# Attention passes of a graph network: node work in pairs of tiles, one-hots stored once by the spline pass and loaded

### What is the reference?

```python
for l in range(3):                                   # H = 4 heads of 32
    ht = jnp.einsum('nd,rdo->nro', h, W_rel[l])      # 16 relations
    h_rel = segment_sum(ht[src, etype], dst) + h @ W_loop[l] + b_rel[l]
    z = (h @ W_gat[l]).reshape(n, H, DH)
    el, er = sum(z * attn_l[l], -1), sum(z * attn_r[l], -1)
    e = leaky_relu(el[src] + er[dst], 0.2)
    ex = exp(e - segment_max(e, dst)[dst])
    alpha = ex / segment_sum(ex, dst)[dst]
    h_gat = segment_sum(alpha[:, :, None] * z[src], dst).reshape(n, D) + b_gat[l]
    hc = concatenate([h_rel, h_gat], 1) @ W_fuse + b_fuse
    if l == 0:
        hc = hc * sigmoid(concatenate([hc, tw_mean], 1) @ W_gate + b_gate)
    h = relu(hc)
```

### What was edited?

- The spline pass casts each group's one-hot to bf16 on ScalarE, turns it on TensorE, copies the turned one back on ScalarE and stores both to a DRAM table, 256 KB a group.
- The attention layers build and turn no one-hots. SyncE loads the turned ones and the scores a step ahead of their lookup, and the straight ones behind the flags or after the products that free their buffers; ScalarE casts the straight ones back to fp32. The lookup of the next step moves ahead of the products of groups 0 and 1 of this one, and its PSUM region out of the bank that the exponentials use.
- Node chunks have two tiles (`PAIR`) instead of four, and their parts lie at fixed places over three steps.

```diff
+            if self.halved is not None:
+                dve.wait_ge(self.halved, g - HOTS + 1)
...
+                def turn_hot(g):
+                    pe.wait_ge(halved, g + 1)
+                    if g:
+                        pe.wait_ge(hot_kept, g)
+                    for j in range(TPG):
+                        t = nc.tensor.transpose(ps_hot[:, j, :], hb[:, g % 2, 0, j, :], n.identb[:, :])
+                    t.then_inc(hot_turned, 1)
...
+                                if q not in (0, NG):
+                                    turn_hot(q - 1)
+                            elif kind == "flush":
+                                turn_hot(q)
...
+                def halve_hot(g):
+                    act.wait_ge(e.hot, g + 1)
+                    if g >= 2:
+                        act.wait_ge(hot_stored[g % 2], 16 * (g // 2))
+                    nc.scalar.copy(hb[:, g % 2, 0, :, :], e.oh[:, g % HOTS, :, 0, :]).then_inc(halved, 1)
+
+                def store_hot(g):
+                    act.wait_ge(hot_turned, g + 1)
+                    nc.scalar.copy(hb[:, g % 2, 1, :, :], ps_hot).then_inc(hot_kept, 1)
+                    act.wait_ge(hot_kept, g + 1)
+                    act.wait_ge(halved, g + 1)
+                    act.dma_start(hot_table[g], hb[:, g % 2, :, :, :].rearrange("p a t e -> p (a t e)")).then_inc(hot_stored[g % 2], 16)
...
+    closing = {0: ["gate", "late"], LAYERS - 1: ["out", "late"]}.get(l, [])
+    chains, tiles, splits = ([None] * (n_steps + 1) for _ in range(3))
+    t, waiting, chunks = 0, [], []
+
+    def whole(c):
+        return [(kind, c) for kind in ["take", "den", "fuse"] + closing]
+
+    def tiles_of(c):
+        return [(kind, u) for u in range(c[0], c[0] + c[1]) for kind in ("tile", "split")] if with_tiles else []
+
+    for step in range(1, n_steps):
+        if step >= 2 and chains[step - 2] and with_tiles:
+            waiting += list(range(chains[step - 2][0], sum(chains[step - 2])))
         if waiting:
...
+            tiles[step] = waiting.pop(0)
+            splits[step + 1] = tiles[step]
+        if t + PAIR <= NTABLE and not chains[step - 1] and RING * (step - 1) + 1 >= ready_after((t, PAIR)):
+            chains[step] = (t, PAIR)
+            chunks.append(chains[step])
+            t += PAIR
+    if t < NTABLE:
+        chunks.append((t, NTABLE - t))
+    done, begun = chains[n_steps - 2], chains[n_steps - 1]
+    tail = [("late", done)] if done and closing else []
+    if splits[n_steps] is not None:
+        tail.append(("split", splits[n_steps]))
+    splits[n_steps] = None
+    waiting = [("tile", u) for u in waiting] + (tiles_of(done)[::2] if done else [])
+
+    def with_tile(items):
+        for item in items:
+            tail.append(item)
             if waiting:
...
+                tail.extend([waiting[0], ("split", waiting.pop(0)[1])])
+
+    if begun:
+        with_tile(whole(begun)[2:])
+        waiting += tiles_of(begun)[::2]
+    if t < NTABLE:
+        with_tile(whole(chunks[-1]))
+        waiting += tiles_of(chunks[-1])[::2]
+    while waiting:
+        tail.extend([waiting[0], ("split", waiting.pop(0)[1])])
...
+                def load_scores(st):
+                    for s in range(RING):
+                        g0 = st * RING + s
+                        sp.wait_ge(er_done, g0 + RING + 1)
+                        sp.dma_start(oht[:, s, :, :].rearrange("p t e -> p (t e)"), hot_table[g0, :, TPG * WIN:2 * TPG * WIN]).then_inc(oht_in[s], 16)
+                        base = sp.value_load(n.base[0:1, g0:g0 + 1], min_val=0, max_val=NP - WIN)
+                        sp.dma_start(erw[:, g0 % (2 * RING), :], er_table[bass.ds(base, WIN), :]).then_inc(er_in[g0 % (2 * RING)], 16)
+
+                def load_flags(st):
                     sp.wait_ge(cut, st + 2)
                     sp.dma_start(flags[:, :, :].rearrange("q a e -> q (a e)"), flag_table[st * RING * H:(st + 1) * RING * H, :]).then_inc(flags_in, 16)
-                    for s in range(RING):
-                        g0 = st * RING + s
-                        base = sp.value_load(n.base[0:1, g0:g0 + 1], min_val=0, max_val=NP - WIN)
-                        sp.wait_ge(er_done, g0 + 1)
-                        sp.dma_start(erw[:, g0 % (2 * RING), :], er_table[bass.ds(base, WIN), :]).then_inc(er_in[g0 % (2 * RING)], 16)
+
+                def load_hot(st, s):
+                    g0 = st * RING + s
+                    k = g0 % (2 * RING)
+                    sp.wait_ge(used[k], g0 // (2 * RING) + 1)
+                    sp.dma_start(ohb[:, k, :, :].rearrange("p t e -> p (t e)"), hot_table[g0, :, 0:TPG * WIN]).then_inc(ohb_in[k], 16)
...
-                        load(first)
+                        load_scores(first)
+                        load_flags(first)
+                        for s in range(RING):
+                            load_hot(first, s)
                         for st in range(first, stop):
                             if st + 1 < stop:
-                                load(st + 1)
-                            for kind, q in now(splits, st // 2, st % 2) + now(kinds, st // 2, st % 2):
-                                store(kind, q)
+                                load_scores(st + 1)
+                                load_flags(st + 1)
+                                load_hot(st + 1, 0)
+                                load_hot(st + 1, 1)
+                            for c in now(chains, st // 2, st % 2, 2):
+                                store("late", c)
+                            for t in now(splits, st // 2, st % 2):
+                                store("split", t)
+                            if st + 1 < stop:
+                                load_hot(st + 1, 2)
+                                load_hot(st + 1, 3)
...
-                def turn_hot(i, p, s):
-                    c = 4 * p + s
-                    pe.wait_ge(half_hot, i * 8 + (c + 1))
-                    pe.wait_ge(hot_t, i * 8 + (c + 2))
+                def look_up(i, p):
                     pe.wait_ge(x_ready, i * 2 + (p + 1))
-                    for j in range(TPG):
-                        t = nc.tensor.transpose(ps_t[:, j, :], ohb[:, RING * p + s, j, :], n.identb[:, :])
-                    t.then_inc(hot_turned, 1)
-
-                def look_up(i, p):
-                    pe.wait_ge(hot_t, i * 8 + (4 * p + 6))
-                    pe.wait_ge(scaled, i * 8 + (4 * p + RING))
-                    pe.wait_ge(parted, i * 2 + p)
                     for s in range(RING):
                         pe.wait_ge(er_in[RING * p + s], i * 16 + 16)
+                        pe.wait_ge(oht_in[s], i * 32 + (p * 16 + 16))
                         for j in range(TPG):
                             q = (s * TPG + j) * H * PARTS
                             mm = nc.tensor.matmul(er_ps[:, q:q + H * PARTS], oht[:, s, j, :], erw[:, RING * p + s, :], start=True, stop=True)
                         mm.then_inc(er_done, 1)
...
+                    for c in begun:
+                        node("den", c)
                     if not first:
                         multiply(*before(i, p), 2)
                     pe.wait_ge(grown, i * 2 + (p + 1))
...
                     t.then_inc(back, 1)
                     if not first:
                         multiply(*before(i, p), 3)
-                    for kind, q in now(kinds, i, p):
-                        node(kind, q)
+                    for c in chain:
+                        node("fuse", c)
                     for t in new_tiles:
                         quarter(t, 1)
+                    if not final:
+                        look_up(*after(i, p))
                     multiply(i, p, 0)
                     for t in new_tiles:
                         quarter(t, 2)
-                    if not final:
-                        turn_hot(*after(i, p), 0)
+                    for c in chain:
+                        for kind in closing:
+                            node(kind, c)
                     multiply(i, p, 1)
-                    if not final:
-                        for s in range(1, RING):
-                            turn_hot(*after(i, p), s)
                     for t in new_tiles:
                         quarter(t, 3)
-                    if not final:
-                        look_up(*after(i, p))
                     for t in new_tiles:
                         scores_of(t)
...
-                def look_up(i, p, new_tiles):
-                    def keep_turned(s):
-                        c = 4 * p + s
-                        act.wait_ge(hot_turned, i * 8 + (c + 1))
-                        act.wait_ge(er_done, i * 8 + (c + 1 + RING))
-                        nc.scalar.copy(oht[:, s, :, :], ps_t[:, :, :]).then_inc(hot_t, 1)
-
-                    for s in range(RING):
-                        act.wait_ge(hot[p], i * RING + (s + 1))
-                        nc.scalar.copy(ohb[:, RING * p + s, :, :], oh[:, RING * p + s, :, :]).then_inc(half_hot, 1)
```

(157 more changed lines are left out.)

2 lines of the change are left out of this document (removed).

### What did one profiled run look like?

The page is one execution under the profiler, slowest core; times in us unless marked ns, Lnnn a source line. Parts: engine busy times, 40 slices in busy tenths (PEclk is TensorE's granted clock), DMA queues, the critical chain, the costliest instruction groups (busy, mean ns, idle before and its releaser), DMA issues. The chain is left out here.

```text
span 4192.4 us, 51351 instructions
## 1 busy us (share of the span) xinstructions
PE 2701.6 (64%) x15601; PEld 2089.4 (50%) x15601; DVE 2290.5 (55%) x5882; ACT 866.1 (21%) x1429; POOL 2783.8 (66%) x2930
## 2 busy tenths in 40 slices
PE   2565555656656666455665578887478877477776
PEld 2555543444434454333442566664366655366665
DVE  4233335444445545223334677874577776477776
ACT  1000010000000110111123234444224444322221
POOL 2777757777767777477773777771577773477773
PEclk8777777787778888667667789999789999778888
DMA  3222211222212222124435446664446664544442
GB/s 99 53 55 58 56 46 51 55 58 56 56 47 58 58 58 63 38 67 128 129 108 201 124 110 194 197 204 192 136 109 187 205 205 170 176 110 111 109 110 64
DMA packets 212183, 451.68 MB, mean 108 GB/s; under 512 B 110466, under 2 KB 130482, under 8 KB 202236
## 3 DMA queue, kind: packets, MB, share of 16 engines
q0 software_dynamic: 113152, 261.74, 24.3%
q10 hardware_dynamic: 14788, 106.26, 6.6%
q1 hardware_dynamic: 83926, 79.92, 5.8%
HBM read 277.80 MB, written 169.90 MB: 107 GB/s over the span
## 5 line engine op out<-in xcount | busy, mean ns | idle before, releaser
L1554 POOL DMA_INDIRECT att_g<-g_table,c_i x1248 | 1203.8, 965 | 690.8 <-issue 368.0
L663 POOL DMA_INDIRECT conv_g<-h_table,c_src x832 | 788.0, 947 | 299.7 <-issue 238.9
L696 PE MATMUL conv_sums<-conv_oh,conv_g 128*128 128x256 f32 x1664 | 569.0, 502 | 405.4 <-DMA conv_g<-h_table,c_src 378.0
L696 PEld LDWEIGHTS conv_sums<-conv_oh,conv_g 128*128 128x128 f32 x1664 | 396.1, 249 | 575.3 <-DMA conv_g<-h_table,c_src 479.4
L1619 PE MATMUL att_ps<-att_oh,att_g 128*128 128x128 f32 x2496 | 606.3, 328 | 63.0 <-DVE acc L1888 46.2
L1620 PE MATMUL att_ps<-att_oh,att_g 128*128 128x128 f32 x2496 | 529.2, 297 | 0.0
L663 POOL DMA_INDIRECT mean_g<-h_table,c_src x416 | 394.9, 949 | 173.8 <-issue 164.0
L1619 PEld LDWEIGHTS att_ps<-att_oh,att_g 128*128 128x128 f32 x2496 | 433.0, 214 | 145.0 <-issue 119.4
L663 POOL DMA_INDIRECT rel_g<-m_table,c_i x416 | 394.0, 947 | 162.8 <-issue 161.0
L1620 PEld LDWEIGHTS att_ps<-att_oh,att_g 128*128 128x128 f32 x2496 | 426.9, 214 | 0.0
L698 PE MATMUL mean_sums<-mean_oh,mean_g 128*128 128x128 f32 x832 | 222.1, 359 | 217.4 <-DMA mean_g<-h_table,c_src 206.9
(11 more groups left out here) (319 smaller groups left out, 4230.3 us busy)
## 6 DMA issues: line engine op xcount, KB each, us to landing
g_table<-att_st ACTq DMA_DIRECT2D x24, 2080.0 KB
g_table<-x ACTq DMA_DIRECT2D x24, 2080.0 KB
g_table<-rel_st SPq DMA_DIRECT2D x12, 2080.0 KB
g_table<-acc SPq DMA_DIRECT2D x12, 2080.0 KB, 8.7
att_g<-g_table,c_i POOLq DMA_INDIRECT x1248, 2.8
conv_g<-h_table,c_src POOLq DMA_INDIRECT x832
mean_g<-h_table,c_src POOLq DMA_INDIRECT x416
rel_g<-m_table,c_i POOLq DMA_INDIRECT x416
```

What stands on the lines that cost most here:

```text
L663: pool.indirect_dma_start(self.g[:, b, j, :], None, self.table, bass.IndirectOffsetOnAxis(ap=self.idx[:, t:t + 1], axis=0)).then_inc(part. ...
L696: ins = mm(self.ps[:, s, 0:2 * WIN], self.g[:, b, j, :], self.oh[:, k, j, :, :].rearrange("p a w -> p (a w)"), start=first, stop=last)
L1554: pool.indirect_dma_start(g[:, k, j, :], None, table, bass.IndirectOffsetOnAxis(ap=n.c_i16[:, t:t + 1], axis=0)).then_inc(part.got[k], 16)
```

### What were the times without the change?

| | |
|---|---|
| time, median of 3 | 4193.66 us (4191.1 to 4195.27) |
| the profiled execution's time and span | 4194.75 us, 4192.4 us |
| TensorE matmul busy | 2701.6 us, 64% |
| VectorE busy | 2290.5 us, 55% |
| ScalarE busy | 866.1 us, 21% |
| GpSimd busy | 2783.8 us, 66% |
| HBM | 277.80 MB read, 169.90 MB written |

### What did the forecast say?

GpSimd was taken to bound the attention layers' steps, with the drains as the larger part to gain. The sum was 4193.7 - 45 (wait) - 42 (drains) - 10 (lookup) + 5 (spline pass) = 4102 us, range 4060 to 4155.

### Did it help?

The edit saved 0.53% of the run time.

The changed kernel takes 4170.44 us (median of 5, 4163.34 to 4179.24) against 4193.66 us before: a ratio of 0.9947, 95% interval 0.993 to 0.9965, some 23 us faster. The profiled execution is the fastest of the five (4163.34 us, span 4161.5 us), so the trace shows 31 us of gain, 8 more than the medians.

A forecast was written before the change was run, and what follows sets the result against it.

The forecast's parts named there:

- The steps' wait: Attention steps: of GpSimd's 60.9 us wait for the matmul that frees a buffer, 45 us is won back.
- The reading of the bound: Attention layers: GpSimd bounds the steps, so removed one-hot work is mostly off the path and can win back 60.9 us.
- the term that charged nothing for the loads: Attention layers: some 80 MB of added loads, beside gathers that leave the queues room, cost 0 us.
- its way to the other side: Attention steps: loads crowd gathers or arrive behind waiting SyncE, 2.5 us more per step, about 4335 us; slower 0.08.
- Moving the lookup: Last two steps of three attention layers: the score lookup ahead of two products saves 10 us, at most some 16.
- The drains: After the last steps of attention layers 0 and 1: five table tiles fewer left over save 42 us.
- The count of tiles: Tiles left after the last step of layers 0 and 1: 9 and 8 before, 6 and 6 with pairs.
- The price of a tile: Drain from 2880 to 2940 us: 14.9 MB, about 7 tiles of 2080 KB, so some 8.4 us a tile.
- The spline pass: Spline pass: added cast, copy, four transposes and 256 KB store per group of four gathers, charged 5 us.

### Why was the prediction wrong: the direction held, the middle of the layers gave nothing?

The prediction was 4102 us (4060 to 4155), a gain of 92 us; the kernel took 4170.44 us, a gain of 23 us. The kernel did get faster, clear of the noise, but by a quarter of what was forecast, and the time lies outside the range.

**The main cause.** In the two layers that write table tiles, the change moved the score lookup ahead of the products on TensorE, which took them in the order of the program (in one step that stalled, the products start at 2740.58 us, behind the last lookup at 2740.36). Its loads, to which the change added 128 KB one-hots, stand on SyncE behind a store that waits for VectorE's split, the new scores of a tile, at the end of a step. They were issued late and beside a 2080 KB tile store, at a DMA share of 1.0, the lookup waited for them 58.5 us in sum with the products behind it, and GpSimd waited 63.0 us for the buffers of those products, where it was to win back 60.9 us. With the lookup put back behind the products, and nothing else changed, GpSimd's wait was 4.8 us and the time 4118.66 us. With the lookup left in front and its loads issued ahead of that store, the wait was 1.9 us and the time 4118.96 us. Either way some 50 us come back (by the medians 52 us, by the ratios to the kernel before 47), and the kernel is 1.7% faster than before in place of 0.5%. The bytes count as well: with the order unchanged and a quarter of the one-hots' bytes loaded, GpSimd's wait was 20.8 us. TensorE's clock is not the cause: from 2520 to 2820 us the granted clock fell from 0.97 to 0.91 with the change, and it was 0.92 and 0.90 in the two runs in which the wait was gone.

**The steps' wait, -45 us predicted, +2 us measured: the step that failed.** The reading of the bound was right: gathers pace the layers, and the 60.9 us that GpSimd waited for buffers is all that work on other engines can give. It is also true that it could be won, since with the lookup put back 4.8 us were left; whether the one-hot work that is gone won it, or the new places of the node work, no run separates. What failed is the term that charged nothing for the loads, because the queues had room, together with the path: the lookup's early place was counted as a gain only, and the products behind it were not asked about. Room for the bytes was not enough: the price came from late loads that were large and stood ahead of the products. The prediction named a waiting SyncE queue in its way to the other side, but as 2.5 us in each of 78 steps; it was a few us in some steps of two layers, 32 waits in all, the longest 5.8 us.

**Moving the lookup, -10 us predicted as a gain at the steps' ends.** From the last gather to the end the kernel is 4.4 us shorter, and exactly as much with the lookup put back (47.7 us both). The waits ahead of the layers are the same as well (230.5 and 229.3 us). So this gain isn't the lookup's; its early place bought nothing there, and with its loads where they stood it cost 58 us of GpSimd's wait. What brought the 4.4 us, no run shows.

**The drains, -42 us predicted, -30.2 us measured.** A drain is the wait ahead of a layer while the tiles left over from the layer before are finished; ahead of layer 1 it fell from 110.6 to 90.9 us, ahead of layer 2 from 96.6 to 86.1 us. The count of tiles was right, 17 before and 12 after. The price of a tile was read off the drain's GB/s as 8.4 us, as if the transfer set its pace. With chunks of four tiles in the new schedule, hence four tiles more, these two waits rose by 17.4 us: 4.3 us a tile. So five tiles make some 22 us (an estimate from these 4.3 us); the remaining 8 us presumably come from node work that the new schedule moved out of the drains, which no run tested by itself. Other work than the transfer sets the pace for part of a drain (after the change it moves only 168 to 247 GB/s where it had moved 212 to 320), and an average over the whole stretch charges that part to the tiles.

**The spline pass, +5 us predicted, nothing measured.** The gathers of this pass and the one behind it run from 630.8 to 1688.8 us before, and from 631.1 to 1687.8 us after. From 640 to 1160 us ScalarE's busy time rose from 3.3 to 123.9 us and the DMA share from 0.21 to 0.35, and GpSimd's busy time there is the same (386.3 and 386.8 us).

**The loads' own price** is there, but small: with the stall gone by the lookup put back, 1248 gathers are busy 1217.0 us in place of 1206.3 us, and with a quarter of the bytes 1204.8 us. That is some 11 us, and with 7 us more of issue time it covers the difference between the 58 us that GpSimd's wait lost there and the 43 us by which the profiled span shrank.

What stays open: 7 us by which the median of the changed kernel lies above its profiled execution; no trace shows a slower one.

### What carries over to other kernels?

When an operand that was made on the chip becomes a load, ask first where in the issuing queue the load stands and what that queue waits for ahead of it, and then what its bytes cost. An instruction moved ahead in an engine's program takes its waits along, as the lookup did here with the products behind it: put it where its latest input is sure to be there, or move that input's issue by as much. Either edit alone brought the 50 us here, so test them singly.

### What did the runs show of the hardware?

- A 3 KB load of scores, issued at 2734.79 us, released the lookup at 2740.36 us, 5.6 us later, while the DMA share stood at 1.00 (2729 to 2736 us) and 1.04 (2736 to 2741 us). By the profile it was this small load that came last, and not the 128 KB one-hot issued 1.6 us ahead of it on the same queue. The Trainium skill, in "DMA: Bandwidth & Descriptors", section "Queues, rings and completion order", has each DMA engine take turns between the queue rows, a packet at a time. No run here shows the turns, or splits the 5.6 us between SyncE's own loads and the tile's store on ScalarE's queue.
- TensorE ran slower after the wait as well. After the lookup's idle time the granted clock from 2741 to 2747 us was 0.54, close to the lower of its two levels (1.2 of 2.4 GHz), and group 0's products took 4.5 us (2740.58 to 2745.07) where the step's earlier ones, at 0.97, took 2.4 us (2731.27 to 2733.71):

```profile
2729.00:2736.00 7.00, 6.91 (x48) 5.55 (x47) 6.02 (x21) 1.23 (x4) 4.80 (x5) 0.97 1.00 395
2736.00:2741.00 5.00, 1.40 (x18) 1.15 (x19) 1.66 (x5) 1.06 (x2) 3.78 (x4) 0.87 1.04 289
2741.00:2747.00 6.00, 6.00 (x24) 4.79 (x24) 1.59 (x7) 0.21 (x1) 1.34 (x2) 0.54 0.10 27
```

  Behind the window and its length, the columns are busy us of TensorE, its weight loads, VectorE, ScalarE and GpSimd, then the clock, the DMA share and GB/s.
- Issuing a load isn't always equally short: the median of the 312 issues of turned one-hots on SyncE is 0.43 us. The first one of layer 0, at 2299.33 us, took 5.26 us, and the next load in that queue was issued at 2305.40 us; among the steps the longest took 1.90 us.
